# Zero stores moved under the routing, row-tile blocks joined, transfers cut up, scatter split: attention and routed experts on one core

## The edit

- The sorted rows are zeroed in the opening stage: GpSimd fills a buffer `zeros` at the start, and after the router's sigmoid ScalarE's queue issues 20 stores of 1 MB, ahead of ScalarE's weight splits. Before, the sync queue issued 32 stores of 640 KB at the head of the stream, ahead of the first expert weights.
- In each unit the transposes and scores of row tiles 2 and 0 (`t20`, `s20`) come right behind those of 3 and 1. The first tick, the projections of k and v and the gate product, which stood between them, come after. ScalarE's and VectorE's orders follow.
- The scatter of a unit is split in two halves, of which the second comes behind the second normalisation; the scatter begins at unit 2 instead of 4, and the ticks with it.
- Transfers of the stream are cut into halves or quarters and issued at four points of a unit, where the sync queue waits for TensorE to get there (`pace`). The packing of expert e moves from unit 2e to 2e+2, with three buffers instead of two.

The core of the diff (the remaining lines adapt waits and slices to the smaller pieces):

```diff
+FIRST_SCATTER = 2
...
+                act.wait_ge(zeroed, 1)
+                def clear(n):
+                    rows = SLOTS // ZERO_PARTS
+                    act.dma_start(dram["queued"][bass.ds(n * rows, rows), :].rearrange("(p q) d -> p (q d)", p=P),
+                                  zeros[:, :]).then_inc(zero_stored, DMA)
...
                 act.activation(probs[:, :, :], probs[:, :, :], ACT.Sigmoid).then_inc(sig_done, 1)
+                for n in range(ZERO_PARTS):
+                    clear(n)
                 act.wait_ge(stage_loaded, (len(loads) + 3) * DMA)
...
                 act.activation(shared[:, HI, :], shared_in[:, :], ACT.Copy).then_inc(shared_hi, 1)
+                act.wait_ge(zero_stored, ZERO_PARTS * DMA)
...
-        raw = [nc.alloc_sbuf_tensor_at(f"d_raw{r}", [P, WROW], F32, offset=w_at[r] + WROW * 4) for r in range(2)]
+        raw = [nc.alloc_sbuf_tensor_at(f"d_raw{r}", [P, WROW], F32, offset=w_at[r] + WROW * 4) for r in range(3)]
...
-        ZERO_ROWS = P * 5
-        ZERO_PARTS = SLOTS // ZERO_ROWS
         SCATTER_AT = {FIRST_SCATTER + n: (n // 2, n % 2) for n in range(2 * B)}
-        PACK_AT = {2 * e: e for e in range(E)}
+        PACK_AT = {2 * e + 2: e for e in range(E)}
...
-            kinds = ["t3", "t3", "t1", "t1", "s3", "s3", "s1", "s1", "k", "v", "gate", 0, "t20", "t20", "s20", "s20",
-                     "q", "o", "up", 1, "w"]
+            kinds = ["t3", "t3", "t1", "t1", "s3", "s3", "s1", "s1", "t20", "t20", "s20", "s20", 0, "k", "v", "gate", "q",
+                     "o", "up", 1, "w"]
...
+                def pace(u, slot):
+                    if not 0 <= u < UNITS:
+                        return
+                    if slot < 2 or u + 2 >= UNITS:
+                        sp.wait_ge(t_ready, 3 * u + (3 if slot else 1))
+                    else:
+                        sp.wait_ge(p_ready, 2 * (u + 2) + slot - 1)
...
+                def load_rows(s, q):
+                    if s >= 2 and q == 0:
                         sp.wait_ge(queued[s % 2], s // 2 * 2 * QT * DMA)
-                    sp.dma_start(rows[s % 2][:, :, :], dram["xn"][s]).then_inc(rows_loaded[s % 2], DMA)
...
+                def load_pack(e, n):
+                    if e >= 3 and n == 0:
+                        sp.wait_ge(pack_stored[e % 3], e // 3 * HALVES * DMA)
+                    to = raw[e % 3][:, n * WPART:(n + 1) * WPART]
+                    src = ins["L0_ffn_experts_" + ("wg", "wu", "wd")[n]][e]
+                    if n < 2:
+                        to, src = to.rearrange("p (k f) -> p k f", k=KD), src.rearrange("(k p) f -> p k f", p=P)
+                    sp.dma_start(to, src).then_inc(pack_loaded[e % 3], DMA)
...
-                load_xnt(0)
-                load_base(0)
+                    sp.dma_start(out_d[b, :, two, :], acc[b % 2][:, two, :]).then_inc(stored[b % 2], DMA)
+                for k in range(KD):
+                    for hl in range(HALVES):
+                        load_xnt(0, k, hl)
+                for part in range(2):
+                    load_base(0, part)
+                load_normal(0, 0)
                 sp.dma_start(bo[:, :], ins["L0_attn_bo"].rearrange("(a n) -> a n", a=1).broadcast_to([P, D])
                              ).then_inc(bo_loaded, DMA)
-                load_xnt(1)
-                sp.wait_ge(zeroed, 1)
-                for n in range(ZERO_PARTS):
-                    sp.dma_start(dram["queued"][n * ZERO_ROWS:(n + 1) * ZERO_ROWS, :].rearrange("(p q) d -> p (q d)", p=P),
-                                 w[2][:, :, :].rearrange("p a n -> p (a n)")[:, 0:5 * D].bitcast(F32)
-                                 ).then_inc(zero_stored, DMA)
-                load_rows(0)
-                load_rows(1)
+                load_normal(0, 1)
+                for k in range(KD):
+                    for hl in range(HALVES):
+                        load_xnt(1, k, hl)
+                for s in range(2):
+                    for q in range(QT):
+                        load_rows(s, q)
...
+                    for slot in range(4):
+                        pace(u, slot)
+                        if 0 <= u < 2 * E:
+                            if u % 2 == 0 and slot >= 2:
+                                load_pack(u // 2, slot - 2)
+                            if u % 2 and slot == 2:
+                                load_pack(u // 2, 2)
+                        if u - 1 in PACK_AT and slot == 3:
+                            store_pack(PACK_AT[u - 1], HI)
+                        if u - 2 in PACK_AT and slot == 1:
+                            store_pack(PACK_AT[u - 2], LO)
+                        for back in (1, 2):
+                            s, part = SCATTER_AT.get(u - back, (None, None))
+                            if part == 1 and s + 2 < B and slot < 2:
+                                load_rows(s + 2, (back - 1) * 2 + slot)
+                        if k == PAIRS - 2 and b >= 0 and b + 2 < B:
+                            if slot == 0:
+                                sp.wait_ge(p_ready, 2 * PAIRS * (b + 1))
+                                sp.wait_ge(v_ready, PAIRS * (b + 1))
+                            load_xnt(b + 2, slot // 2, slot % 2)
...
                         scores(1, u)
+                    if attends:
+                        transposes(20, u)
+                    if there("s20", u):
+                        scores(20, u)
+                    ticks(u, 0)
                     if there("k", u):
                         project("k", u)
                         project_v(u)
                     if there("gate", u):
                         expand("gate", u)
-                    ticks(u, 0)
-                    if attends:
-                        transposes(20, u)
-                    if there("s20", u):
-                        scores(20, u)
                     if there("q", u):
                         project("q", u)
...
                     if attends:
                         take_probs(3, u)
                         take_probs(1, u)
+                        take_probs(20, u)
                     if ahead:
                         exponential(3, 0, u + 1)
-                    if there("k", u):
-                        split_projected("k", u)
-                    if ahead:
                         exponential(3, 1, u + 1)
                         exponential(1, 0, u + 1)
...
+                    if there("v", u) and u % 2 == 0:
+                        take_v(u)
+                    if there("gate", u):
+                        gate(u)
+                    if ahead:
+                        exponential(0, 0, u + 1)
+                        exponential(0, 1, u + 1)
                     if there("q", u):
                         split_projected("q", u)
+                    if u in PACK_AT:
+                        split_pack(PACK_AT[u])
...
                     if ahead:
                         maximum(3, 0, u)
                         maximum(3, 1, u)
+                    if attends:
+                        take_probs(20, u)
+                    if ahead:
                         maximum(1, 0, u)
-                    if there("k", u):
-                        split_projected("k", u)
-                    if ahead:
                         maximum(1, 1, u)
-                    if there("v", u) and u % 2:
-                        take_v(u)
-                    if there("gate", u):
-                        gate(u)
+                        maximum(2, 0, u)
+                        maximum(2, 1, u)
+                        maximum(0, 0, u)
+                        maximum(0, 1, u)
+                        invert(31, u + 1)
                     n = tick(u, 0)
                     if "gu" in n:
                         slot_gate(n["gu"])
                         slot_widen(n["gu"])
                     if "xt" in n:
                         split_xt(n["xt"])
-                    if attends:
-                        take_probs(20, u)
-                    if ahead:
-                        invert(31, u + 1)
-                        maximum(2, 0, u)
-                        maximum(2, 1, u)
-                        maximum(0, 0, u)
-                        maximum(0, 1, u)
+                    if there("k", u):
+                        split_projected("k", u)
                     if "gu" in n:
                         split_slots(n["gu"])
-                    if u in PACK_AT:
-                        split_pack(PACK_AT[u])
+                    if there("v", u) and u % 2:
+                        take_v(u)
+                    if there("gate", u):
+                        gate(u)
                     if there("q", u):
                         split_projected("q", u)
-                    done = [m for m, item in enumerate(ITEMS) if item[0] == u - 1]
-                    for n in range(2):
-                        for m in done:
-                            add_routed(m, n)
+                    if ahead:
+                        invert(20, u + 1)
```

(125 more changed lines are left out.)

19 lines of the change are left out of this document (removed).

## The program it belongs to

```python
xn = layernorm(x)                                   # x: 16 x 512 x 256, f32
# attention: 16 heads of 64, causal
wei = softmax(causal(q @ k.T * 64 ** -0.5)); attn = (wei @ v).reshape(B, T, 1024) @ Wo + bo
# feed-forward: one shared expert and the best 2 of 16 by the router
r = sigmoid(xn @ gate_w + gate_b); vals, idx = top_k(r, 2); vals = vals / sum(vals)
ffn = xn + mlp(xn, shared) + sum_j vals[j] * mlp(xn, experts[idx[j]])
mlp(x, w) = (silu(x @ wg) * (x @ wu)) @ wd          # 256 -> 128 -> 256
out = x + attn + ffn
```

## Where the time went without the edit

| what | value |
|---|---|
| time, median of 3 runs (lowest to highest) | 2114.62 us (2113.19 to 2117.73) |
| profiled execution: its own time, its span | 2114.39 us, 2112.6 us |
| busy: TensorE products, weight loads | 1924.0 us (91%), 1721.1 us (81%) |
| busy: VectorE, ScalarE, GpSimd | 1427.1 us, 1231.5 us, 1029.8 us |
| end of the opening stage, from the chain of waits | 193 us |
| granted clock of TensorE, mean of the span | 0.957 |
| zero stores into `queued_rows` | 32 of 640 KB |

### One profiled run, no edit

How to read it: one execution, slowest core, us unless ns; L and a number is a source line. 1 busy time by engine, 2 the same in 40 slices (tenths; PEclk the granted TensorE clock), 3 DMA queues, 4 the chain that set the end, 5 groups by cost and what they waited for, 6 DMA issues and landing times.

```text
span 2112.6 us, 53067 instructions
## 1 busy us (share of the span) xinstructions
PE 1924.0 (91%) x20356; PEld 1721.1 (81%) x20356; DVE 1427.1 (68%) x4091; ACT 1231.5 (58%) x3328; POOL 1029.8 (49%) x1515
## 2 busy tenths in 40 slices
PE   4642299999999999999999999999999999999998
PEld 3421288888888899999999999999999888888877
DVE  4666266767676666666666666666666778777775
ACT  2230266666666666666666666666666666655554
POOL 0032147777767644343443434344343667676752
PEclk9755699999999999999999999999999999999999
DMA  9843923434332234444444444444442233333210
GB/s 270 300 153 109 381 71 135 140 133 136 131 131 101 96 112 150 145 131 151 133 147 146 135 151 137 144 137 144 149 137 94 76 106 106 106 116 106 84 54 11
DMA packets 149649, 284.92 MB, mean 135 GB/s; under 512 B 25248, under 2 KB 102816, under 8 KB 147360
## 3 DMA queue, kind: packets, MB, share of 16 engines
q1 hardware_dynamic: 125600, 185.12, 26.4%
q0 software_dynamic: 23808, 96.49, 13.5%
HBM read 169.36 MB, written 112.20 MB: 133 GB/s over the span
## 4 chain that ended last, share of the span: by engine, by line
PE 67%; POOL 12%; issue 9%; DVE 2%; ACT 1%; DMA 1%; POOLq 0%; SPq 0%; DVEq 0%
PE d_bank L767 14%; PE d_bank L819 10%; PE d_bank L805 9%; PE d_bank L794 8%; PE d_bank L780 6%; PE d_bank L835 6%; POOL d_probs L1268 6%; PE d_bank L873 5%; POOL queued_rows L1231 4%; PE d_bank L860 3%; PE d_bank L851 2%; PE d_bank L883 1%; POOL d_rows L1259 1%; PE d_bank L840 1%; DVE d_acc L1147 0%
## 5 line engine op out<-in xcount | busy, mean ns | idle before, releaser
L1268 POOL TENSOR_SCALAR d_probs<-d_probs,d_inverse 128x512 f32<-128x512 f32 (+3 forms) x1024 | 558.6, 561 | 770.5 <-DVE d_inverse L1062 768.8
L936 ACT ACTIVATE d_probs<-d_probs,d_bias 128x512 f32<-128x512 f32 (+3 forms) x1024 | 566.7, 556 | 277.7 <-DVE d_bias L1056 277.5
L1056 DVE CUSTOM_DVE_ANT_0 d_probs<-d_bank,mask 128x512 f32<-128x512 f32 (+3 forms) x1024 | 447.4, 483 | 11.8 <-PE d_bank L805 1.1
L767 PE MATMUL d_bank<-d_xnt,wqk_all 128*128 128x512 f32 x1536 | 428.6, 415 | 29.0 <-DMA d_xnt<-xnt_split 29.0
L767 PEld LDWEIGHTS d_bank<-d_xnt,wqk_all 128*128 128x128 f32 x1536 | 271.9, 190 | 101.9 <-DMA d_xnt<-xnt_split 29.9
L819 PE MATMUL d_bank<-d_probs_t,d_v 128*64 128x128 f32 x5120 | 310.7, 277 | 38.8 <-issue 38.8
L819 PEld LDWEIGHTS d_bank<-d_probs_t,d_v 128*64 128x64 f32 x5120 | 279.8, 138 | 54.6 <-issue 42.8
L805 PE MATMUL d_bank<-d_ks,d_qs 64*128 64x512 f32 (+3 forms) x3072 | 309.8, 332 | 15.3 <-DVE d_base L1092 7.6
L805 PEld LDWEIGHTS d_bank<-d_ks,d_qs 64*128 64x128 f32 x3072 | 245.6, 185 | 36.1 <-DVE d_base L1092 10.3
L794 PEld LDWEIGHTS d_bank<-ident_r,d_probs_moved 64*128 64x128 f32 x5120 | 228.8, 135 | 48.9 <-issue 36.4
L794 PE MATMUL d_bank<-ident_r,d_probs_moved 64*128 64x64 f32 x5120 | 257.0, 245 | 7.5 <-POOL d_probs L1268 7.2
(11 more groups left out here) (126 smaller groups left out, 2307.8 us busy)
## 6 DMA issues: line engine op xcount, KB each, us to landing
queued_rows<-d_w SPq DMA_DIRECT2D x32, 640.0 KB, 17.4
d_x<-queued_rows SPq DMA_DIRECT2D x80, 256.0 KB, 3.2
routed_rows<-d_y SPq DMA_DIRECT2D x80, 256.0 KB, 3.6
xnt_split<-a_xnt SPq DMA_DIRECT2D x16, 1024.0 KB, 4.2
d_xnt<-xnt_split SPq DMA_DIRECT2D x32, 512.0 KB, 5.7
expert_rows<-d_w SPq DMA_DIRECT2D x16, 768.0 KB
a_x_in<-in_L_attn_x SPq DMA_DIRECT2D x16, 512.0 KB, 4.9
xn_rows<-a_xn SPq DMA_DIRECT2D x16, 512.0 KB, 5.6
```

Source lines behind the costliest of these rows:

```text
L767: last = pe.matmul(to[:, :], wqk[:, n % PAIRS, "qk".index(kind), wa, k, :], xnt[n // PAIRS % 2][:, xb, k, :], start=first, stop=(k == KD - ...
L936: act.activation(part, part, ACT.Exp, bias=bias[:, i, h:h + 1], scale=-1.0, accum_out=total[which][:, at % 4:at % 4 + 1]).then_inc(exp_don ...
L1056: dve.tensor_tensor_reduce(out=probs[:, i, h, 0:cols], in0=bank(f"s{fill}", u, h)[:, at * P:at * P + cols], in1=mask[:, T - cols:T], scale ...
L1268: pool.tensor_scalar(part, part, inverse[which][:, at % 4:at % 4 + 1], 1.0, ALU.mult, ALU.mult).then_inc(norm_done, 1)
```

## Forecast, written ahead of the run

TensorE was taken to bound the kernel almost everywhere behind the opening. 2114.6 - 40 (opening gap) + 7 (hiding the stores) - 24 (join) + 8 (loop) = 2066 us, range 2038 to 2088.

## On the chip

Run time went down by 3.7%.

The kernel after takes 2037.5 us (median of 8 runs, 2033.9 to 2038.5), the kernel before on the same chip 2114.8 us: a ratio of 0.9632, 95% interval 0.9622 to 0.9643, or 77 us less. The profiled execution has a span of 2033.6 us.

The account below looks back on a forecast made before the run.

Parts of the forecast that it names:

- The opening gap: Opening: 38.15 us of issue wait behind 20 MB of zero stores, plus slower products after; zeroing under the routing saves 40 us.
- The price of hiding the stores: Opening stage: ScalarE issues the zero stores for some 20 to 35 us, so the stage ends 0 to 12 us later; 7 taken.
- The join: Row-tile blocks in each unit: one of two changes behind scores goes, 0.19 us over 126 units, 24 us saved.
- The loop over ScalarE, VectorE and GpSimd: Scatter units: third transposes come 3 us earlier, near GpSimd's second normalising; 0.5 us for each of 16 units, 8 us added.
- The slowest rival: Joined order closes a loop between units' third transposes; 1 us lost in each of 126 units, about 2190 us; slower 0.06.
- Hardly a gap inside the units: Behind the opening TensorE bounds almost everywhere, 91% of the span; small transfers and their pacing lie off the path: 0.

## Afterwards

### Why the prediction was wrong, and where it was right

The main causes, each by a run: moving the 20 MB of zero stores under the routing, alone, took 2114.2 us to 2073.2 us, 41.1 us; putting only the join of the two row-tile blocks back raised the changed kernel from 2037.5 to 2058.4 us, so it is worth 20.9 us; what is left of the change, taken together, is the 14.7 us between 2073.2 and 2058.4 us. The forecast had 33, 16 and 0 for the three, so the last is the largest part of the miss.

- **The opening gap, forecast at 40 us: right.** TensorE stood for 38.15 us because the first expert weights lay behind the zero stores in one queue: ScalarE waited 38.55 us for them ahead of a copy that TensorE's weighted sum needs. That sum then took 4.20 us at the lower clock, where it now takes 2.33 us. With the stores moved alone, both are gone.
- **The price of hiding the stores, forecast at 7 us: wrong, it was nothing.** That ScalarE would be held for 20 to 35 us was right (26.65 us), and GpSimd's weight subtractions did end 23 us later, at 191.4 us. But the routing on VectorE ended at 191.5 us, so the slack of some 25 us just covered it; that the two ended within 0.1 us of each other is luck, and a longer hold would likely have made the opening stage longer. I had allowed for up to 12 us beyond the slack, from a hold of up to 35 us.
- **The join, forecast at 24 us of shorter instructions: right in mechanism, somewhat too small.** TensorE's busy time is 26.8 us shorter with it than without it. I priced only the way out of the row tiles, 0.19 us a unit by products behind scores against products behind full-height ones. The way in costs as well. In a unit without ticks, distances between starts show 0.21 us saved on the way out and 0.18 us on the way in, less 0.05 us at other groups. Measured are 0.34 us a unit where nothing waits in the scatter stage and 0.25 us in the units with ticks. With one full-height group put back between the blocks, six units were 0.34 us longer again almost without waits, 12.70 against 12.35 us; that kernel as a whole took 2171.7 us, since VectorE emptied the group's bank too late. The Trainium skill, TensorEngine Tiling (Array Packing), Key Properties, says that a change of tiling mode (not of the tile alone) drains TensorE. The traces agree as far as they go: the cost is there at each change, in rows without a gap; that it is a drain they don't show.
- **The loop over ScalarE, VectorE and GpSimd, forecast at 8 us: real, but not only a new cost.** The changed kernel waits 7.0 us for GpSimd's normalising between 240 and 700 us. The kernel before already waited 6.1 us there. With the whole change but the join this wait is gone; the split of the scatter is the likely reason, which wasn't tried in that order. The join brings about as much back. With the scatter whole again the joined order took 2106.5 us, 69 us more, and 48 us more than the kernel without the join but with the split: the join is worth having only with the split. The slowest rival, 2190 us by a loss of 1 us in every unit, didn't come: from unit 40 to 88, behind the scatter, a unit is 0.25 us shorter with the change, and even with the scatter whole 67 of the 71 us between the two traces are lost by the end of unit 34.
- **"Hardly a gap inside the units", and 0 us for all that is not the zeroing, the join or the loop: this step failed.** What was put at nothing measured 14.7 us. "Hardly a gap" is true of the middle of the trace and not of its end, which I didn't read. From 1780 us on the kernel before waited 12.7 us at the scores, and the granted clock fell to 0.64 to 0.67 in windows of 5 us around the gaps; units 112 to 114 and 120 to 122 took 102.3 us together and now take 87.7 us. With the join undone they still take only 92.9 us. Of the 14.8 us by which the traces of the zeroing alone and of the kernel without the join differ, 10.6 us lie behind unit 92 and 4.7 us in units 1 to 28, where the first waits 4.3 us for GpSimd and the second not at all; the rest nearly cancels. In the changed kernel, starting the scatter two units later again cost 5 us by the medians, putting the routed additions back in the middle of VectorE's order 3 us; both are near the noise. So the place of the gain is shown, and its causes only in part: whether the smaller, paced transfers or the later packing have a share in the remainder wasn't tried and stays open.

### What to carry to other kernels

Price a reordering of TensorE's work by both of its boundaries: take two rows of one shape behind different neighbours, and look at distances between starts, on the way into row tiles as well as out of them. Even in a kernel that is 91% busy, read the last tenth of the trace by itself: here gaps of 0.87 and 1.63 us close together took the clock with them. And an order on TensorE can be limited by a helper: two more indirect transfers ahead of GpSimd's second normalising, in 32 units, cost 69 us, since the way round ScalarE, VectorE and GpSimd had become longer than the unit.

### What the runs showed of the hardware

- Once more in and out of 64-row tiles costs 0.34 us in units without ticks (0.21 us out, 0.18 us in, 0.05 us given back) and 0.25 us in units with them (16.40 against 16.15 us), in the lengths and start distances of the instructions and not as idle time.
- Issuing 20 stores of 1 MB from ScalarE's queue took 28.1 us and held ScalarE for 26.65 us of it; the 32 stores of 640 KB from the sync queue took 42.2 us before. The issue of large stores wasn't free for the engine that owned the queue.
- With the scatter whole, 36 us more of waits for GpSimd (45.5 against 9.2 us) came with 34 us more of busy time for the same instructions, and the kernel took 69 us more: granted clock 0.91 against 1.00 between 300 and 580 us.
- Two gaps of TensorE, 0.87 and 1.63 us with 0.96 us of products between them, were followed by some 7 us at a granted clock of 0.50, in which six 512-column products took 2.93 instead of 1.64 us.
